# Moving the feature map's sum to GpSimd, routing weights to ScalarE, and three of four score banks off VectorE's mask

**Trace summary.** How to read it: one execution, slowest core, us unless ns; L and a number is a source line. 1 busy time by engine, 2 the same in 40 slices (tenths; PEclk the granted TensorE clock), 3 DMA queues, 4 the chain that set the end, 5 groups by cost and what they waited for, 6 DMA issues and landing times. The chain is left out here.

```text
span 1015.8 us, 26804 instructions
## 1 busy us (share of the span) xinstructions
PE 886.1 (87%) x8318; PEld 791.8 (78%) x8318; DVE 670.4 (66%) x2248; ACT 503.3 (50%) x1269; POOL 581.6 (57%) x717
## 2 busy tenths in 40 slices
PE   4778883999999879998989898988788899999995
PEld 3668872999999867776767686756588799999995
DVE  5787744787776558786768585756245577777443
ACT  4454420566665356655546454635132366666421
POOL 4898863567766256647484646554233176666541
PEclk9888995999999979999999897979689899999998
DMA  7644122444543643335151504040513544554499
GB/s 205 197 158 150 70 80 95 111 130 135 138 128 99 105 62 43 51 78 116 33 126 23 126 2 106 8 141 27 182 43 101 199 127 127 136 130 135 102 194 251
DMA packets 78534, 113.54 MB, mean 112 GB/s; under 512 B 9376, under 2 KB 67584, under 8 KB 76352
## 3 DMA queue, kind: packets, MB, share of 16 engines
q0 software_dynamic: 34208, 56.65, 23.9%
q1 hardware_dynamic: 44192, 55.18, 19.5%
HBM read 59.54 MB, written 52.26 MB: 110 GB/s over the span
## 5 line engine op out<-in xcount | busy, mean ns | idle before, releaser
L937 POOL DMA_INDIRECT expert_out<-MEM,YIDX x142 | 147.3, 1037 | 90.5 <-ACT MEM L1066 87.5
L1495 PE MATMUL PSA<-EGUh,MEMR 128*128 x568 | 174.7, 349 | 2.1 <-issue 2.0
L903 POOL DMA_INDIRECT expert_rows<-MEM,POSU x128 | 126.9, 992 | 63.6 <-issue 33.5
L1438 PE MATMUL PSA<-MEMR,SGUh 128*128 128x256 f32 x720 | 156.7, 301 | 1.5 <-issue 1.5
L1438 PEld LDWEIGHTS PSA<-MEMR,SGUh 128*128 128x128 f32 x720 | 122.2, 195 | 3.2 <-issue 3.1
L1495 PEld LDWEIGHTS PSA<-EGUh,MEMR 128*128 128x128 f32 x568 | 104.5, 191 | 4.8 <-issue 4.3
L1438 PE MATMUL PSA<-MEMR,SGUl 128*128 128x256 f32 x360 | 106.5, 296 | 0.0
L1453 PE MATMUL PSA<-SDh,MEMR 128*128 128x256 f32 (+1 forms) x384 | 90.0, 298 | 16.9 <-DVE MEMR L1224 9.4
L1034 ACT ACTIVATE MEM<-PSA 128x256 f32<-128x256 f32 (+1 forms) x96 | 36.4, 381 | 127.7 <-PE PSA L1438 65.0
L1215 DVE TENSOR_TENSOR MEM<-PSA,MEM 128x256 f32<-128x256 f32 (+1 forms) x96 | 40.3, 420 | 86.4 <-ACT MEM L1034 66.5
L1495 PE MATMUL PSA<-EGUl,MEMR 128*128 x284 | 92.7, 326 | 0.0
(11 more groups left out here) (177 smaller groups left out, 2507.3 us busy)
## 6 DMA issues: line engine op xcount, KB each, us to landing
MEM<-expert_rows SPq DMA_DIRECT2D x142, 130.0 KB
X<-expert_out POOLq DMA_DIRECT2D x32, 512.0 KB, 6.9
rows_turned<-EGUl SPq DMA_DIRECT2D x7, 1024.0 KB, 6.0
MEMR<-rows_turned SPq DMA_DIRECT2D x7, 1024.0 KB, 7.2
X<-in_L_attn_x SPq DMA_DIRECT2D x8, 512.0 KB, 4.9
X<-in_L_attn_bo POOLq DMA_DIRECT2D x8, 512.0 KB, 9.1
out<-X SPq DMA_DIRECT2D x8, 512.0 KB, 5.2
expert_rows<-FILL SPq DMA_DIRECT2D x30, 130.0 KB
```

The source lines that it names most:

```text
L903: pool.indirect_dma_start(out=rows_d[n.f], out_offset=bass.IndirectOffsetOnAxis(ap=POSU[:, k, i:i + 1], axis=0), in_=XN[n.xn][:, c, :], in ...
L937: pool.indirect_dma_start(out=y_d[f], out_offset=bass.IndirectOffsetOnAxis(ap=YIDX[:, j % 8:j % 8 + 1], axis=0), in_=YS[j % 3], in_offset= ...
L1438: last = mm(t[0:h, w * HALF:(w + 1) * HALF], SGU[b][:, w, k, j * P:j * P + h], XT[slot][a][:, k, hf * HALF:(hf + 1) * HALF], start=i == 0, ...
L1495: last = mm(t[:, 0:2 * HE], XGR[j % 2][a][:, k, :], EGU[b][:, bass.ds(e, 1), k, :], start=i == 0, stop=i == 3 * KD - 1)
```

**Timings so far.**

| | before |
|---|---|
| median of 3 runs | 1016.06 us (1013.63 to 1238.82) |
| the profiled execution, its time | 1017.5 us |
| its span | 1015.8 us |
| TensorE (PE) busy | 886.1 us, 87% of the span |
| weight loads (PEld) | 791.8 us, 78% |
| VectorE (DVE) busy | 670.4 us, 66% |
| GpSimd (POOL) busy | 581.6 us, 57% |
| ScalarE (ACT) busy | 503.3 us, 50% |

**Computes.**

```python
x = x + 0.5 * ffn(layernorm(x))        # x: 4 x 1024 x 256, f32
x = x + attn(layernorm(x))
x = x + 0.5 * ffn(layernorm(x))        # the same weights again

def attn(x):                           # 16 heads of 16
    q, k, v = heads(x @ Wq), heads(x @ Wk), heads(x @ Wv)
    q, k = rope(q), rope(k)
    beta = clip(sigmoid(x @ Wg + bg), 0.8, 0.9995)
    pq, pk = elu(q) + 1, elu(k) + 1
    # for each step t:  S = S*beta + pk v^T;  z = z*beta + pk;  y = pq S / (pq.z + 1e-6)
    return y @ Wo + bo

def ffn(x):                            # 8 experts of 176, two per token, one shared of 352
    logits = x @ gate_w.T
    w, idx = top_k(softmax(logits), 2);  w = w / w.sum()
    out = sum over the two experts of w * (silu(x @ w_gate[e]) * (x @ w_up[e])) @ w_down[e]
    return out + sigmoid(x @ shgate_w) * ((silu(x @ shw_gate) * (x @ shw_up)) @ shw_down)
```

**Patch.**

- In attention, VectorE masks one score bank instead of two, ScalarE copies three and GpSimd masks those three.
- The feature map was max(x + 1, exp(-relu(-x))) with its last step on VectorE. It becomes relu(x) + exp(-relu(-x)): ScalarE has a third activation, and the sum is on GpSimd.
- The values were copied out of PSUM by ScalarE and scaled by GpSimd; VectorE now does both in one multiplication, and writes the added column.
- The weights of the routing (five small operations) go from VectorE to ScalarE, as does one step of the decay; the running counts are one scan and one addition instead of four additions.
- All offsets of the plan differ. Scatters of one group stand a tile apart in attention (every = 1.0 instead of 0.12), and the shared expert's low part is on VectorE from the offset -0.49 on instead of 4.75 (low_dve), on GpSimd before it.

```diff
-WHEN = dict(scores=-0.17, mask=-0.08, select=0.26, turn_copy=-0.54, back=1.14, attend=1.41, proj=-1.77, rope=-1.53, v_copy=-1.62, scale_v=-0.75,
-            rope_sum=-1.4, turn=-0.54, values=0.49, ocopy=0.79, wo_turn=1.55, wo_copy=1.58, state=0.29, phi_exp=-1.11, state_sum=0.51,
-            state_scale=1.02, wo=1.88, phi=-0.97, wo_add=1.99, tile_stats=-8.3, tile_stats2=2.83, sum=-11.69, bias=-1.12, stats=-5.18, power=-4.89,
-            scale=-4.61, xt=-3.9, xt_copy=-3.85, xt_low=-3.71, beta=-1.81, beta_tanh=-1.67, beta_decay=-1.53, decay=-1.26, decay_read=-1.17)
-WHEN2 = dict(stats=5.9, power=6.15, scale=6.08, xt=6.82, xt_copy=6.91, xt_low=6.86, gap=0.1, rout=7.5, rout_copy=7.49, rturn=7.71, top=7.86,
-             top_tanh=8.1, weights=7.94, rank=8.71, place=8.71, scatter=11.35, every=0.12)
-FEED = dict(split=-1.59, split_every=0.34, stats=-3.41, power=-2.77, scale=-2.5, half=0.15, xt=-1.88, xt_copy=-1.76, xt_low=-1.75, gap=0.09,
-            rout=-1.31, rout_copy=-1.41, rturn=-1.12, top=-1.2, top_tanh=-1.16, weights=-0.98, rank=-0.65, place=-0.8, scatter=-0.48, every=0.18,
-            unit=-0.87, unit_every=0.2, table=-0.51, ends=-0.44, slots=3.76, blank=-2.13, fixed=0.29, low_dve=4.75)
+WHEN = dict(scores=-0.06, mask=0.15, select=0.3, turn_copy=-0.37, back=0.9, attend=1.22, proj=-1.79, rope=-1.6, v_copy=-1.27, rope_sum=-1.12,
+            turn=-0.55, values=0.49, ocopy=0.69, wo_turn=1.5, wo_copy=1.65, state=0.32, phi_exp=-0.86, state_sum=0.87, state_scale=1.43, wo=1.87,
+            phi=-0.92, wo_add=2.04, tile_stats=-8.14, tile_stats2=2.47, sum=-11.04, bias=-0.65, stats=-5.1, power=-4.97, scale=-4.66, xt=-4.18,
+            xt_copy=-4.17, xt_low=-4.02, beta=-2.79, beta_tanh=-2.8, beta_decay=-2.56, decay=-2.38, decay_read=-1.88)
+WHEN2 = dict(stats=5.87, power=5.96, scale=6.3, xt=6.69, xt_copy=6.88, xt_low=6.91, gap=0.1, rout=7.34, rout_copy=7.27, rturn=7.72, top=7.93,
+             top_tanh=7.84, rank=8.79, place=8.93, scatter=9.9, every=1.0)
+FEED = dict(split=-1.52, split_every=0.29, stats=-3.17, power=-3.02, scale=-2.42, half=0.18, xt=-1.98, xt_copy=-2.03, xt_low=-2.03, gap=0.08,
+            rout=-1.56, rout_copy=-1.51, rturn=-1.39, top=-1.39, top_tanh=-1.15, rank=-0.74, place=-0.64, scatter=-0.57, every=0.14, unit=-1.35,
+            unit_every=0.21, table=1.04, ends=-2.04, slots=-1.5, blank=0.45, fixed=3.48, low_dve=-0.49)
 RAMP = (6, 7)
-UNITS = dict(fill=-12.3, fill_every=0.66, after=32.79, after_every=0.33)
+UNITS = dict(fill=-11.47, fill_every=0.59, after=33.15, after_every=0.36)
 AFTER_UNITS = 14
 LAG = 3
 
 SLOT_OF = ((0, 1, 2, 0, 4, 3, 1, 2), (0, 2, 1, 3, 4, 2, 0, 5))
 ROUTE_SLOT = 5
+MB = 1
...
-        TOPI = sb("TOPI", [P, 2, GT])
+        CS = sb("CS", [P, E * GT])[:, :]
...
-        AM = [part(8 * P).rearrange("p (b i t) -> p b i t", b=2, i=4) for _ in range(2)]
+        AMS = part(16 * P).rearrange("p (b i t) -> p b i t", b=4, i=4)
...
-            def scale_v(n):
-                va = VA[n % 3]
-                idec = IDEC[n // GT % 2][:, n % GT, :]
-                if n % GT == 0:
-                    taken(pool, ("decay", n // GT))
-                pool.wait_ge(s_vc, n + 1)
-                nc.gpsimd.tensor_tensor(va[:, :, 0:DH], va[:, :, 0:DH], bc(idec, 2, DH), ALU.mult)
-                nc.gpsimd.tensor_copy(va[:, :, DH], idec).then_inc(s_va, 1)
+            def phi(n):
+                pool.wait_ge(s_ex, n + 1)
+                if n >= 2:
+                    ready(pool, ("ds" if n - 2 < NT - B else "turn", n - 2))
+                nc.gpsimd.tensor_tensor(QK[n % 2], RC, RT, ALU.add).then_inc(s_qk, 1)
...
             def select(n):
                 pool.wait_ge(s_mcopy, n + 1)
-                nc.gpsimd.affine_select(AM[1], AM[1], [[0, 2], [0, 4], [1, P]], ALU.is_ge, 0.0, base=0, channel_multiplier=-1).then_inc(s_select, 1)
+                nc.gpsimd.affine_select(AMS[:, MB:4], AMS[:, MB:4], [[0, 4 - MB], [0, 4], [1, P]], ALU.is_ge, 0.0, base=0, channel_multiplier=-1).then_inc(s_select, 1)
...
                 a(GTH[:, :], GAP[:, :], ACT.Tanh, scale=0.5)
                 a(SGT[:, :], LG[:, :, E], ACT.Tanh, scale=0.5).then_inc(s_e2, 1)
+                if n.kind == "F" and n.f == 0 and n.g == 0:
+                    act.wait_ge(s_tables, 16)
+                xn, tiles = XN[n.xn], slice(n.g * GT, (n.g + 1) * GT)
+                a(xn[:, :, D + 1], tok[:, tiles], ACT.Copy)
+                a(xn[:, :, D], IDX[:, :, 0], ACT.Copy)
+                act.wait_ge(s_e2, q + 1)
+                a(xn[:, :, D + 2], GTH[:, :], ACT.Copy, scale=-0.5)
+                a(xn[:, :, D + 3], GTH[:, :], ACT.Copy, scale=0.25, bias=0.25)
+                a(SGC[:, tiles], SGT[:, :], ACT.Copy, scale=0.25, bias=0.25).then_inc(s_wt, 1)
...
+                taken(act, ("beta", g))
+                a(BT, BT, ACT.Copy, scale=0.5, bias=0.5).then_inc(s_bt, 1)
 
             def phi_exp(n):
                 act.wait_ge(s_ro, n + 1)
                 a(RT, RC, ACT.Relu, scale=-1.0).then_inc(s_rl, 1)
                 act.wait_ge(s_rl, n + 1)
-                a(RT, RT, ACT.Exp, scale=-1.0).then_inc(s_ex, 1)
+                a(RT, RT, ACT.Exp, scale=-1.0)
+                a(RC, RC, ACT.Relu).then_inc(s_ex, 1)
...
-                a(AM[1], SCORES[:, 2:4], ACT.Copy).then_inc(s_mcopy, 1)
+                a(AMS[:, MB:4], SCORES[:, MB:4], ACT.Copy).then_inc(s_mcopy, 1)
...
             def top(r):
                 n = norms[r]
-                tiles = slice(n.g * GT, (n.g + 1) * GT)
+                q = n.f * NG + n.g
                 t = ready(dve, ("rturn", r))[:, 0:P].rearrange("p (c e) -> p c e", c=GT)
                 if r == 0:
                     dve.wait_ge(s_const, 16)
                     dve.wait_ge(s_tables, 16)
+                if q > 0:
+                    dve.wait_ge(s_wt, q)
                 v.tensor_copy(LG[:, :, :], t[:, :, 0:E + 1]).then_inc(free(("rturn", r)), 1)
                 settle()
                 for c in range(GT):
                     v.max(TOP[:, c, :], LG[:, c, 0:E])
                 settle()
-                v.tensor_tensor(GAP[:, :], TOP[:, :, 1], TOP[:, :, 0], ALU.subtract).then_inc(s_gap, 1)
+                v.tensor_tensor(GAP[:, :], TOP[:, :, 1], TOP[:, :, 0], ALU.subtract)
                 for c in range(GT):
-                    v.max_index(IDX[:, c, :], TOP[:, c, :], LG[:, c, 0:E])
-                settle()
-                v.tensor_copy(TOPI[:, :, :].rearrange("p k c -> p c k"), IDX[:, :, 0:2])
-                v.tensor_copy(XN[n.xn][:, :, D + 1], tok[:, tiles])
-                settle()
-                v.tensor_copy(XN[n.xn][:, :, D], TOPI[:, 0, :])
-                v.tensor_tensor(HOT, bc(bc(iota[:, 0:E], 1, GT), 1, 2), bc(TOPI[:, :, :], 3, E), ALU.is_equal)
-                settle()
-                v.tensor_tensor(MX, HOT[:, 0], HOT[:, 1], ALU.add)
+                    last = v.max_index(IDX[:, c, :], TOP[:, c, :], LG[:, c, 0:E])
+                last.then_inc(s_gap, 1)
+                settle()
+                v.tensor_tensor(HOT, bc(bc(iota[:, 0:E], 1, GT), 1, 2), bc(IDX[:, :, 0:2].rearrange("p c k -> p k c"), 3, E), ALU.is_equal)
                 if n.g == 0:
                     v.memset(RUN[:, 0, :], 0.0)
                 settle()
-                for c in range(GT):
-                    i = n.g * GT + c
-                    last = v.tensor_tensor(RUN[:, i + 1, :], RUN[:, i, :], MX[:, c, :], ALU.add)
-                    settle()
-                last.then_inc(s_hot, 1)
-
-            def weights(r):
-                n = norms[r]
-                tiles = slice(n.g * GT, (n.g + 1) * GT)
-                dve.wait_ge(s_e2, n.f * NG + n.g + 1)
-                v.tensor_scalar(XN[n.xn][:, :, D + 2], GTH[:, :], -0.5, None, ALU.mult)
-                v.tensor_scalar(XN[n.xn][:, :, D + 3], GTH[:, :], 0.25, 0.25, ALU.mult, ALU.add)
-                v.tensor_scalar(SGC[:, tiles], SGT[:, :], 0.25, 0.25, ALU.mult, ALU.add).then_inc(s_wt, 1)
...
             def shared_add(f, g, hf, m):
                 i = g * GT + 2 * hf
                 dve.wait_ge(s_dn, m + 1)
+                dve.wait_ge(s_wt, f * NG + g + 1)
                 if f == 1 and g in LATE:
...
             def beta_decay(g):
-                taken(dve, ("beta", g))
-                v.tensor_scalar(BT, BT, 0.5, 0.5, ALU.mult, ALU.add)
-                settle()
+                dve.wait_ge(s_bt, g + 1)
                 v.tensor_scalar(BT, BT, BETA_MIN, BETA_MAX, ALU.max, ALU.min)
...
-                settle()
+                if n >= 1:
+                    dve.wait_ge(s_qk, n)
                 v.tensor_tensor(rc, t, cos, ALU.mult)
...
-            def phi(n):
-                dve.wait_ge(s_ex, n + 1)
-                if n >= 2:
-                    ready(dve, ("ds" if n - 2 < NT - B else "turn", n - 2))
-                v.scalar_tensor_tensor(QK[n % 2], RC, 1.0, RT, ALU.add, ALU.max).then_inc(s_qk, 1)
+            def v_copy(n):
+                g, c = n // GT, n % GT
+                idec = IDEC[g % 2][:, c, :]
```

(65 more changed lines are left out.)

**Outcome.** The edit saved 3.0% of the run time.

The changed kernel takes 986.85 us (median of 9 runs), the kernel before 1018.08 us in the runs beside it: a ratio of 0.9696, 95% interval 0.967 to 0.9723. It is faster by 31 us. (Two slow executions, 1238.82 us of the kernel before and 1118.45 us of the changed one, are left out of the ratio.) TensorE's busy time fell from 886.1 to 863.3 us with the same 8318 matmuls.

The account below looks back on a forecast made before the run. The prediction took TensorE as attention's limit, busy 46.01 of 50 us, with some 29 us idle there to win at most. It summed 6 us in attention and 7 us in the first stage to 13 us: 1003 us, range 980 to 1026.

Parts of the forecast that it names:

- within 2%: Whole kernel: time within 2% of the kernel before, chance 0.51; faster by over 2% had 0.32, slower 0.17.
- I count 6 us of the 29 won: Attention: 6 us won of some 29 us of TensorE idle time over 32 tiles.
- no longer hold GpSimd's list for one long block: Attention: spread scatters stop blocking GpSimd's list for one long stretch; no size of its own.
- Some 29 us over 32 tiles ... the most that a better division can bring.: Attention: TensorE idles about 0.9 us per 11.2 us tile, the most a better division among other engines can bring.
- the mask: Attention, per tile: VectorE loses half of its mask, 0.61 us.
- the select: Attention, per tile: GpSimd gains 0.55 us of select.
- the sum on GpSimd: Attention, per tile: GpSimd gains a sum of 1.27 us.
- the values on VectorE: Attention, per tile: VectorE gains the scaling of the values plus a small column, 0.6 us.
- set no pace: Attention: no other engine comes above three quarters of a tile, so TensorE stays the limit.
- I count 7 us: First stage: 7 us won, from weight loads' 8.9 us wait for GpSimd's low part and earlier last-group routing.
- The other side: Attention: GpSimd's list waits for ScalarE, longer paths come 1 us a tile late, about 1045 us; slower by over 2%: 0.17.

Follow-up runs that it names:

- run 11: Not a follow-up run: words of "TensorE had run 11 to 12 us at a mean clock of 0.68 to 0.74", a duration in the kernel before.

**Why the prediction had the direction right and less than half of the gain.**

The forecast was 1003 us, with 980 to 1026, and "within 2%" as the likeliest outcome; measured were 986.85 us. The time lies in the range, but the gain is 31 us and not 13. The 13 were a sum of 6 us in attention and 7 in the first stage. Attention won 41 us, and the first stage won nothing.

**The main cause.** The change wins by spreading the scatters of the second routing: two a tile instead of eight back to back. In the old kernel that alone gave 991.99 us from 1017.78; in the new kernel, with all else kept, putting the bunch back gave 1025.65 us. In the old kernel the bunch stopped TensorE inside the product with the values, for some 3 us in one tile of four, and TensorE then ran at a lower granted clock: between the first and the last scores the clock was 0.93 with the bunch and 0.99 without it, and the same matmuls took 303.3 and 282.4 us of busy time.

**The step that failed: "I count 6 us of the 29 won" in attention.** The 6 us are worked out from no row. Spread scatters stood among their reasons, as a side effect ("no longer hold GpSimd's list for one long block"), and without a price. That term alone measured 25.8 us. Its mechanism was off as well for the old kernel: with the scatters spread and GpSimd's list held for as long by other instructions, it took 996.77 us, 5 us more than without the hold (10 by the kernel before that ran beside it, 1012.05 us), with no gaps in the value product. In the new order the held list is what counts: held alone it cost 47 us.

**"Some 29 us over 32 tiles ... the most that a better division can bring."** The size of TensorE's idle time was read well: 31.2 us between the first and the last scores. But the bound took busy time as a floor, although the 50 us that it was read from (TensorE busy 46.01) have a granted clock of 0.90 in the same line. From the kernel before to the changed one idle time fell to 18.1 us, and busy time, for nearly the same matmuls (7 more of 3849), from 303.3 to 286.6 us: over half of the 30 us there came out of what had counted as busy. Behind four of the five bursts in attention TensorE had run 11 to 12 us at a mean clock of 0.68 to 0.74; only behind the first it was back at 1.00 by 486 us. With the 11 us behind the last scores, attention won 41.

**The new division of work.** The durations were forecast well for the mask (0.61 us less; measured 1218 to 687 ns), the select (0.55 more; 1096 to 1562 ns) and the sum on GpSimd (1.27; 1.32 us), and low for the values on VectorE (0.6 us; 412 and 703 ns). That it would set no pace is shown for the mask: divided as before, the changed kernel takes 983.53 us. All of the change but the spreading brings 991.99 to 986.85 us, 0.5%, which the intervals (0.9709 to 0.9817 and 0.967 to 0.9723) don't separate. By one profile of each that is a gain and a loss of the same size: against the kernel with spread scatters alone the way from the first scores to the last Wo is 20 us shorter, with TensorE's 11.7 us of waits for VectorE's last addition gone, while the first scores come 8 us later and the way from the last Wo to the second pass is 9 us longer. Which parts of the division or of the offsets do either was not tried.

**"I count 7 us" in the first stage.** That step failed too. VectorE took over nearly all of the low parts (31 of 36, where it had 7), and the weight loads' wait for GpSimd's fell from 8.9 to 3.9 us, not to nothing; but with 7.7 us of new idle time that has no releaser in the profile they waited 15.2 us in all, where it had been 14.4. The second stage started at 179.6 instead of 176.6 us, and over the runs at 176.0 to 184.3 in four profiles of the new order, 174.2 to 177.7 in four of the old. The first scores came 9.0 us later in all; why the way to them grew by 6 us more was not tried.

**The other side**, GpSimd's list waiting and the longer feature map, 1045 us (1 us on 32 tiles makes 1048 from 1016), didn't come about, but the risk is real: the new order, with the feature map's sum on GpSimd and three banks freed by ScalarE, is the more sensitive one. Ten powers on GpSimd once in four tiles cost it 47 us (1034.1 us), and the old order with spread scatters 5 (996.77). The bunch costs it 38.8 us where it cost the old order 25.8; with the bunch the new division takes 0.7% more than the kernel before.

**What to carry to other kernels.**

Read the pace tile by tile before the averages: one tile in four at 17 us among tiles of 9 to 11 points to something periodic, here a block of eight transfers, while no engine's busy share says so. On an engine that works in order, a block of background instructions belongs spread between the steps that others wait for, the more so once such a step is moved onto that engine. And busy time at a lowered clock isn't a floor: idle time is paid twice, once as idle and again in the stretch that follows at the lower clock.

**What the runs showed of the hardware.**

During eight indirect scatters issued back to back, TensorE stopped again and again, for 0.3 to 1.0 us at a time, inside a run of matmuls that has no wait: 2.8 to 3.4 us of gaps in each of the five bursts in the attention of the kernel before, in small matmuls (128x32 weights, 128 columns). The product with the values began there with the third scatter, so what the first two do can't be read from it. In the new order, with the bunch put back, TensorE's other products, most with 128x128 weights, ran through the later scatters without a gap (494.0 to 499.7 us), and the value product, beside the first two scatters, had 0.3 to 0.7 us of gaps.

With two scatters at a time the value product ran through in all 32 tiles of the changed kernel (1.08 us each), eight times while a scatter was being issued. With the mask divided as before it had a gap of 0.3 us in one tile of four, so two scatters don't always leave it alone. With GpSimd held by ten powers, in a single run, there were no gaps. With the 1 MB store moved away the gaps were 3.0 to 3.5 us, as before.

What TensorE lacks there (the profile says "issue") stays open. Late program code is not what the trace shows: between 523.7 and 529.4 us, with five gaps in the value product, it has one packet of the instruction queues.
